# Edge records of a graph network: stored to DRAM in edge order, and scattered to their slots in chunks from the middle of the counts on

### Which function is being tuned?

```python
def _L0_gnn_ref(x, Ws_self, Ws_neigh, bs, src, dst):       # three layers
    deg = jax.ops.segment_sum(jnp.ones_like(dst, dtype=x.dtype), dst, num_segments=n)
    inv_deg = (1.0 / jnp.clip(deg, 1.0))[:, None]
    h = x
    for l in range(n_layers):
        neigh = jax.ops.segment_sum(h[src], dst, num_segments=n) * inv_deg
        h = h @ Ws_self[l] + neigh @ Ws_neigh[l] + bs[l]
        if l != n_layers - 1:
            h = jax.nn.relu(h)
    return h

def _L1_gnn_ref(x, idx_i, idx_j, f_ij, rcut_ij, r_ij, ...):
    # per edge: features f_ij (20), cutoff rcut_ij (1), direction u (3)
    u = r_ij / jnp.linalg.norm(r_ij, axis=-1, keepdims=True)
    h = shifted_softplus(f_ij @ Wf1 + bf1)
    W = (h @ Wf2 + bf2) * rcut_ij[:, None]
    # messages from xs[idx_j], xv[idx_j], u and W, summed over the edges of a node
    agg = jax.ops.segment_sum(x_ij, idx_i, num_segments=n)
    ...

x = _layernorm(x + _L0_gnn_ref(x, ..., src, dst))
x = _layernorm(x + _L1_gnn_ref(x, src, dst, edge_attr_20, edge_weight, edge_attr_3, ...))
```

### Which lines change?

SP stores each finished piece to a DRAM tensor `edge_rows` in edge order, after the load of block 6 of x. GpSimd waits for the three stores and for half of the groups to be counted (46 of 92), and then brings the records back in 17 chunks of ten tiles, in two halves of a buffer that lies over `key`, and scatters each tile from there. The waits for the pieces' scatters in VectorE and ScalarE become waits for the stores. The load of the slots waits for all scatters as before.

```diff
-    BATCH = 8
+    CHUNK = 10
...
+    edge_rows = nc.dram_tensor("edge_rows", (E, REC), F32, kind="Internal").ap()
...
-        key = sb("key", [EP, 4, ET])
+        key_home = sb("key", [EP, 4 * ET])
+        key = key_home[:, :].rearrange("p (i t) -> p i t", i=4)
         lo1, hi1, own_u, dst_u = (key[:, i, :] for i in range(4))
+        chunk_rows = key_home[:, 0:2 * CHUNK * REC].rearrange("p (h t c) -> p h t c", h=2, c=REC)
...
             for b in range(4, NB):
                 sp.wait_ge(s["h_turned"], b - 3)
                 load_x(b, b)
+                if b == 6:
+                    by_row = edge_rows.rearrange("(p t) c -> p (t c)", p=EP)
+                    sp.wait_ge(s["rec_padded"], 2 * len(PIECES))
+                    for i, (a, z) in enumerate(PIECES):
+                        sp.wait_ge(s["edge_copied"], 2 * i + 2)
+                        sp.wait_ge(s["dir_ready"], i + 1)
+                        sp.dma_start(by_row[:, a * REC:z * REC], pieces[i].rearrange("p t c -> p (t c)")
+                                     ).then_inc(s["rows_saved"], 16)
...
-            for i, (a, z) in enumerate(PIECES):
-                pool.wait_ge(s["edge_copied"], 2 * i + 2)
-                pool.wait_ge(s["dir_ready"], i + 1)
-                for t in range(a, z):
-                    half_done = scattered[i][(t - a) // BATCH % 2]
-                    if (t - a) % BATCH == 0:
-                        atleast(pool, half_done, 16 * BATCH * ((t - a) // BATCH // 2))
+            pool.wait_ge(s["rows_saved"], 16 * len(PIECES))
+            pool.wait_ge(s["group_counted"], G // 2)
+            by_row = edge_rows.rearrange("(p t) c -> p (t c)", p=EP)
+
+            def load_chunk(i):
+                atleast(pool, scattered[i % 2], 16 * CHUNK * (i // 2))
+                pool.dma_start(chunk_rows[:, i % 2, :, :].rearrange("p t c -> p (t c)"),
+                               by_row[:, i * CHUNK * REC:(i + 1) * CHUNK * REC]).then_inc(chunk_loaded[i % 2], 16)
+
+            load_chunk(0)
+            for i in range(ET // CHUNK):
+                if (i + 1) * CHUNK < ET:
+                    load_chunk(i + 1)
+                pool.wait_ge(chunk_loaded[i % 2], 16 * (i // 2 + 1))
+                for t in range(CHUNK):
                     pool.indirect_dma_start(
-                        out=slots[:, :], out_offset=bass.IndirectOffsetOnAxis(ap=row_i[:, t:t + 1], axis=0),
-                        in_=pieces[i][:, t - a, :], in_offset=None).then_inc(half_done, 16)
+                        out=slots[:, :], out_offset=bass.IndirectOffsetOnAxis(ap=row_i[:, i * CHUNK + t:i * CHUNK + t + 1], axis=0),
+                        in_=chunk_rows[:, i % 2, t, :], in_offset=None).then_inc(scattered[i % 2], 16)
...
-            for i in range(2):
-                all_scattered(act, i)
+            act.wait_ge(s["rows_saved"], 16 * len(PIECES))
...
-            all_scattered(dve, 0)
+            dve.wait_ge(s["rows_saved"], 16 * len(PIECES))
```

More of the change, by code:

```diff
@@ L87, in gnn_resnorm @@
     RING = 8
-    BATCH = 8
+    CHUNK = 10
+    assert ET % CHUNK == 0
     slots = nc.dram_tensor("edge_slots", (P * T, REC), F32, kind="Internal").ap()
+    edge_rows = nc.dram_tensor("edge_rows", (E, REC), F32, kind="Internal").ap()
     table = nc.dram_tensor("node_rows", (NP, D), F32, kind="Internal").ap()
@@ L144, in gnn_resnorm @@
         bucket_end = sb("bucket_end", [EP, NB + 1])
-        key = sb("key", [EP, 4, ET])
+        key_home = sb("key", [EP, 4 * ET])
+        key = key_home[:, :].rearrange("p (i t) -> p i t", i=4)
         lo1, hi1, own_u, dst_u = (key[:, i, :] for i in range(4))
+        chunk_rows = key_home[:, 0:2 * CHUNK * REC].rearrange("p (h t c) -> p h t c", h=2, c=REC)
+        assert 2 * CHUNK * REC <= 4 * ET
         R_AT = -(-nc.sbuf_base // 64) * 64
@@ L293, in gnn_resnorm @@
             "consts_made", "zeroed", "eps_made", "rounded", "sort_step", "src_raised", "dst_raised", "counts_ready", "blocks_known", "totals_ready",
-            "rec_padded", "edge_copied", "norm_sq",
+            "rec_padded", "edge_copied", "rows_saved", "norm_sq",
             "norm_ready", "dir_ready", "row_known", "key_ready", "spread_made", "lo_distance", "lo_batch", "placed", "slots_known", "at_zeroed",
@@ L350, in gnn_resnorm, with all_scattered @@
         PREPARED = 10
-        scattered = [[sem(f"scattered_{i}_{h}") for h in range(2)] for i in range(len(PIECES))]
-        def all_scattered(eng, i):
-            a, z = PIECES[i]
+        scattered = [sem(f"scattered_{h}") for h in range(2)]
+        chunk_loaded = [sem(f"chunk_loaded_{h}") for h in range(2)]
+        def all_scattered(eng):
             for h in range(2):
-                atleast(eng, scattered[i][h], 16 * sum(1 for t in range(z - a) if t // BATCH % 2 == h))
+                eng.wait_ge(scattered[h], 16 * CHUNK * len(range(h, ET // CHUNK, 2)))
         def lo_on_act(t):
@@ L422, in _ @@
             sp.wait_ge(s["dense_ready"], LAYERS * NB)
-            for i in range(len(PIECES)):
-                all_scattered(sp, i)
+            all_scattered(sp)
             for buf, w in ((rec[:, :], slot_rows), (wf2_raw[:, :], w_f2),
@@ L468, in _ @@
             pool.wait_ge(s["pads_written"], 16 * PAD_PARTS)
-            pool.wait_ge(s["rec_padded"], 2 * len(PIECES))
             pool.wait_ge(s["row_known"], 1)
-            for i, (a, z) in enumerate(PIECES):
-                pool.wait_ge(s["edge_copied"], 2 * i + 2)
-                pool.wait_ge(s["dir_ready"], i + 1)
-                for t in range(a, z):
-                    half_done = scattered[i][(t - a) // BATCH % 2]
-                    if (t - a) % BATCH == 0:
-                        atleast(pool, half_done, 16 * BATCH * ((t - a) // BATCH // 2))
+            pool.wait_ge(s["rows_saved"], 16 * len(PIECES))
[11 more added lines that the diff above has]
+                for t in range(CHUNK):
                     pool.indirect_dma_start(
-                        out=slots[:, :], out_offset=bass.IndirectOffsetOnAxis(ap=row_i[:, t:t + 1], axis=0),
-                        in_=pieces[i][:, t - a, :], in_offset=None).then_inc(half_done, 16)
+                        out=slots[:, :], out_offset=bass.IndirectOffsetOnAxis(ap=row_i[:, i * CHUNK + t:i * CHUNK + t + 1], axis=0),
+                        in_=chunk_rows[:, i % 2, t, :], in_offset=None).then_inc(scattered[i % 2], 16)
             pool.wait_ge(s["slots_known"], 3)
```

### What did one profiled run look like?

One profiled execution on the slowest core, in us unless ns is written; L12 is line 12 of the kernel. 1 busy time (PEld: TensorE's weight loads), 2 busy tenths in 40 slices (PEclk: granted clock), 3 DMA queues, 4 the chain that ended last, 5 costly groups with the idle time before them and its releaser, 6 DMA issues.

```text
span 1222.4 us, 21993 instructions
## 1 busy us (share of the span) xinstructions
PE 1130.9 (93%) x4560; PEld 718.9 (59%) x4561; DVE 897.9 (73%) x2268; ACT 749.1 (61%) x1738; POOL 599.8 (49%) x605
## 2 busy tenths in 40 slices
PE   1798889999999999999986999999999999999997
PEld 0465645555568778778874555555555555555557
DVE  9999986766644422233466988999899899998957
ACT  3555456666642221130036988888888888898876
POOL 2687788885000000000014677777777777777730
PEclk9989989999999999999987999999999999999999
DMA  7212111110001110010044777777778778787763
GB/s 255 68 34 48 12 13 11 11 12 8 0 3 35 43 35 2 1 43 28 25 176 119 166 189 180 181 189 182 181 185 186 179 187 185 182 190 180 179 138 109
DMA packets 49789, 126.92 MB, mean 104 GB/s; under 512 B 10125, under 2 KB 16597, under 8 KB 49485
## 3 DMA queue, kind: packets, MB, share of 16 engines
q0 software_dynamic: 33408, 99.40, 36.1%
q1 hardware_dynamic: 16330, 26.85, 6.4%
HBM read 66.88 MB, written 10.92 MB: 64 GB/s over the span
## 4 chain that ended last, share of the span: by engine, by line
PE 51%; DMA 13%; DVE 12%; issue 10%; POOL 7%; ACT 4%; POOLq 1%; ACTq 0%; DVEq 0%
DMA agg<-sums_sb 13%; PE ps L1347 11%; PE ps L1236 9%; PE ps L1304 9%; DVE spread L952 6%; PE ps L1311 6%; POOL hid L537 3%; PE ps L1435 3%; PE ps L1436 3%; PE ps L1422 3%; POOL rows L492 2%; PE ps L1255 1%; POOL rec_f L529 1%; PE ps L1227 1%; PE ps L1420 1%
## 5 line engine op out<-in xcount | busy, mean ns | idle before, releaser
L492 POOL DMA_INDIRECT rows<-node_rows,gather_idx x184 | 195.0, 1060 | 74.9 <-POOL gather_idx L487 36.7
L1422 PE MATMUL ps<-WF,hid 128*128 128x512 f32 x552 | 194.7, 461 | 0.0
L1436 PE MATMUL ps<-msg,hot 128*128 128x512 f32 x368 | 187.8, 592 | 0.0
L1435 PE MATMUL ps<-msg,hot 128*128 128x512 f32 x368 | 187.7, 591 | 0.0
L761 ACT ACTIVATE msg<-msg,rec 128x128 f32<-128x128 f32 x552 | 178.9, 387 | 5.4 <-DVE msg L1148 5.4
L663 ACT ACTIVATE AT_r<-ps 128x512 f32 (+1 forms) x276 | 125.3, 527 | 70.8 <-PE ps L1311 70.8
L541 POOL MEMSET agg<- 128x5120 f32 x1 | 4.4, 4366 | 325.7 <-PE ps L1236 325.7
L1347 PE MATMUL ps<-GN,AT_r 128*128 128x512 f32 x600 | 143.2, 393 | 3.5 <-DVE GN L935 3.5
L505 POOL DMA_DIRECT2D agg<-sums_sb x92 | 91.8, 998 | 90.9 <-DMA agg<-sums_sb 79.3
L1422 PEld LDWEIGHTS ps<-WF,hid 128*128 128x128 f32 x552 | 106.8, 194 | 43.1 <-issue 30.2
L478 POOL DMA_INDIRECT edge_slots<-erec_b,row_i x96 | 117.2, 1220 | 29.3 <-issue 29.3
(11 more groups left out here) (218 smaller groups left out, 2061.3 us busy)
## 6 DMA issues: line engine op xcount, KB each, us to landing
agg<-sums_sb POOLq DMA_DIRECT2D x92, 512.0 KB, 4.8
x_in<-in_x SPq DMA_DIRECT2D x18, 256.0 KB, 4.0
raw<-in_L_gnn_Ws_neigh SPq DMA_DIRECT2D x3, 1024.0 KB, 6.8
edge_slots<-pads SPq DMA_DIRECT2D x8, 368.0 KB, 10.0
rec<-edge_slots SPq DMA_DIRECT2D x1, 2944.0 KB, 10.0
rows<-node_rows,gather_idx POOLq DMA_INDIRECT x184, 3.7
node_rows<-TAB SPq DMA_DIRECT2D x10, 256.0 KB, 2.7
out<-X SPq DMA_DIRECT2D x9, 256.0 KB
```

The lines of the kernel that those rows point to most:

```text
L492: pool.indirect_dma_start(out=rows[:, h, k, :], out_offset=None, in_=table[:, :], in_offset=bass.IndirectOffsetOnAxis(ap=gather_idx[:, h, ...
L1422: last = mm(ps[:, 2 + k % 2, :], hid[:, h, h_part, k * P:(k + 1) * P], WF[:, w_part, :, :], start=False, stop=(j == 2))
L1435: mm(ps[:, bank, :], own, msg[:, k, M_SA:M_SA + 4, :], start=first, stop=last_k)
L1436: mm(ps[:, bank + 1, :], own, msg[:, k, M_SA + 4:M_ALL, :], start=first, stop=last_k).then_inc(s["edges_summed"], 1)
```

### What were the times without the change?

| what | us |
|---|---|
| median of three runs | 1224.06 |
| the profiled execution's own time | 1224.09 |
| its span | 1222.4 |
| TensorE matmul busy | 1130.9 (93%) |
| VectorE busy | 897.9 (73%) |
| ScalarE busy | 749.1 (61%) |
| GpSimd busy | 599.8 (49%) |
| scatters, first and last start | 37.8 and 296.1 |
| one-hots of the counts (line 1017), first and last start | 156.8 and 344.4 |

### What was expected?

The prediction took VectorE to bound placement and TensorE the counts. It summed 1224.1 - 6.5 (placement without scatters) + 0.5 (scatters under the layers) = 1218.1 us, predicting 1218 us, range 1212.5 to 1223.5 us.

### Faster or slower?

New time over old: 0.9952, so close to no change.

The changed kernel took 1218.5 us, the median of five runs (1217.1 to 1218.85), against 1224.06 us for the kernel before (five runs, 1222.48 to 1225.96): a ratio of 0.9952 with a 95% interval of 0.9938 to 0.9967. Run once more, beside two experiments on another occasion, it took 1215.13 us against 1224.59 us, 0.9925 (0.9904 to 0.9947). The profiled execution spans 1216.8 us, 5.6 us less than before.

A forecast was written before the change was run, and what follows sets the result against it.

The forecast's parts named there:

- VectorE sets the pace of placement, and TensorE that of the counts: Until about 152 us VectorE is busy 23.05 of 24 us; from there to 350 us TensorE 24.1 of 25 us.
- About 0.12 us of VectorE for each of 77 scatters, 7 to 9.5 us, of which 6.5 us come through: In placement, removing about 77 scatters frees 7 to 9.5 us of VectorE time; 6.5 us shorten the kernel.
- The 0.09 us read in the counts: In the counts, VectorE takes 17.46 us beside 17 scatters and 15.93 us beside none: 0.09 us for each scatter.
- The store to DRAM costs nothing: The store of 2.7 MB at 60 to 85 us, where the DMA share is 0.26 or less, costs nothing.
- The scatters under the layers cost 0.5 us: Under the layers VectorE is the limit only at the turns between passes: 0.5 us lost.
- The scatters end near 566 us, with 57 us to spare: Scatters begin near 252 us and end near 566 us; GpSimd's next work begins near 623 us, 57 us spare.
- 2.6 us of landing and 1 us of issue: Each of 17 chunks adds a landing of 2.6 us and about 1 us of issue to the scatters, 61 us.
- The feared late load of the slots: Chunks cost 10 us or more each, scatters outlast the layers, kernel ends near 1240 us; slower at all: chance 0.11.
- The end moves with placement: At the kernel's end, placement's 6.5 us gain less 0.5 us lost under the layers comes through: 1224.1 to 1218.1 us.

### Why was the prediction right?

The main cause of the outcome is that GpSimd's scatters slowed VectorE while VectorE set the pace of placement. With the scatters gone a block of 17 tiles takes 10.75 us instead of 11.30, placement ends 6.9 us earlier, and nothing is given back under counts and layers. The mechanism of the forecast was right; that its 1218 us came so near (1218.5 and 1215.1 us measured) is in part luck, as terms that were too large and terms that it did not have made up for each other. It rested on these steps:

- **VectorE sets the pace of placement, and TensorE that of the counts: right.** With all scatters and the waits for them left out of the old kernel, the counts began at 149.7 us instead of 156.8 us, and the kernel took 1216.1 us against 1224.6 us. In the counts of the changed kernel, ahead of its scatters, VectorE is busy for 15.9 of 25 us, with the scatters of before it was 17.5 us, and TensorE gets 109 instructions through in either.
- **About 0.12 us of VectorE for each of 77 scatters, 7 to 9.5 us, of which 6.5 us come through: the sum was near, its terms were not.** This is the step that was mis-sized. A block loses 0.55 us with 7.6 scatters beside it (11.30 us at 1.49 us each), which is 0.073 us a scatter and 5.6 us for 77. The 0.09 us read in the counts was nearer than the 0.12 us to which it was scaled up by VectorE's busy share. The other 1.3 us or so is a term that the forecast did not have: stretches of 3.4 us in which TensorE was granted 1.2 instead of 2.4 GHz, in four of nine blocks before and three after, each block with one 1.4 to 1.7 us longer. It varies, as the unaltered changed kernel had two in its second profile, so that part of the gain moves from one execution to the next; over all executions the mean granted clock was higher with the change (0.982 to 0.986 against 0.977 to 0.982), so this term may in part be the change's own, which is not shown.
- **The store to DRAM costs nothing: right.** The changed kernel, with its stores, and the old one without scatters or stores both have plain blocks of 10.75 us. Even 76 further writes of 125 rows of 128 bytes, issued by SP at about the scatters' rate, left them at 10.74 us.
- **The scatters under the layers cost 0.5 us: too much, it was nothing.** From the first one-hot of the counts to the end of the layers it is 466.1 or 466.2 us in all eight profiles: with scatters in its first part, in its second part, or in none of it.
- **The scatters end near 566 us, with 57 us to spare: right in kind, chunks dearer than they are.** The last one starts at 543.7 us, and 71.1 us of idling follow. 169 distances of 1.49 us are 252 us of the 292 us from the first start to the last, so each of 16 further chunks cost 2.5 us instead of 3.6: 1.7 us of waiting for the scatters out of its half of the buffer, and the issue of the load. The forecast had put 2.6 us of landing and 1 us of issue. The feared late load of the slots stayed far off.
- **The end moves with placement: nearly.** In the first profile the layers ended 7.0 us earlier and the program 5.6 us earlier, as the messages (the 46 edge groups) lasted 520.8 us instead of 518.5. The second profile of the same kernel had 519.3 us, and which part of such a difference belongs to a kernel was not settled.

The mechanism was tested from both sides. Starting the scatters half way through placement, straight from the pieces, gave blocks of 10.74 us ahead of their start and 11.2 to 11.5 us behind it, and 1220.2 us against 1223.4 us. What slows VectorE is GpSimd at work and not the bytes that move: small writes of the same size, issued by SP, cost nothing (1216.9 us). Three subtractions on GpSimd for every two tiles, with no DMA, took a block to 14.0 to 15.2 us and the kernel to 1248.5 us. In both cases it is the instructions from SBUF to SBUF that grow: a `lo_hot` of 0.24 us takes up to 0.68 us beside scatters and 0.44 us in the median beside subtractions. The Trainium skill, in "Advanced Engine Details and Errata", section "Mode Summary", says that VectorE's second SBUF port is shared with GpSimd, and that two-port instructions and GpSimd's interfere; that fits the split of GN, which reads PSUM and kept its 0.68 us beside both. Whether the slowed instructions use the second port, and so whether the port is the cause, no run here shows. The Trainium skill's page "DMA: Bandwidth & Descriptors", section "SWDGE vs HWDGE vs iDMA", adds that GpSimd writes its descriptors to rings in SBUF, and that DMAs issued from SP never take that path. The run with small writes from SP agrees (10.74 us a block); that the ring writes are what slows VectorE beside a scatter was not tried by itself.

One trap of the two traces is worth knowing. The counts seem to gain another 1.3 us in their first 20 us, and the first pass with the neighbours' weights seems to lose 1.3 us. Both are the place of one low-clock stretch. Windows of the kernel before (PEclk is the third number from the end):

```profile
156.00:160.00 4.00, 2.28 (x7) 1.13 (x8) 3.86 (x12) 0.72 (x1) 3.29 (x3) 0.59 0.12 17
160.00:164.00 4.00, 4.00 (x14) 2.16 (x13) 4.00 (x13) 1.37 (x4) 3.18 (x3) 0.55 0.14 15
...
405.00:409.00 4.00, 4.00 (x20) 3.12 (x18) 1.14 (x3) 1.12 (x2) 0.00 (x0) 1.00 0.00 0
```

And of the changed kernel:

```profile
150.00:154.00 4.00, 3.27 (x10) 1.72 (x11) 4.00 (x13) 0.33 (x2) 0.00 (x0) 0.59 0.03 8
154.00:158.00 4.00, 3.93 (x20) 2.18 (x21) 4.00 (x14) 2.73 (x7) 0.00 (x0) 0.98 0.00 0
403.00:407.00 4.00, 4.00 (x14) 3.18 (x13) 2.53 (x3) 2.56 (x3) 3.35 (x3) 0.57 0.33 78
```

Before, one stretch of 6.8 us lies at the start of the counts. After, 3.4 us lie there and 3.4 us behind the pause between two passes at 403 us. The sum is the same, and so are the 466 us. A look at that pass alone would have blamed the scatters under the layers. The old kernel without any scatter has its low stretch at the same place (its clock is 0.50 from 403 to 406 us).

### What carries over to other kernels?

Where VectorE sets the pace with SBUF-to-SBUF instructions, GpSimd's work beside it is not free: read from the trace what VectorE does per tile with and without it, and put that work where TensorE sets the pace. Buffers that stand in the way can be freed with a store to DRAM and small chunked loads, if the later stage has time to spare; starting half way got part of the gain (3.2 us) with one wait and no store. Before a difference of 1 to 3 us is given to an edit, look where TensorE's low-clock stretches fall, and run the same kernel twice. Read VectorE's pace from the distances between starts and not from one instruction's duration.

### What did the runs show of the hardware?

- A scatter of 125 rows (1.19 us of GpSimd) cost VectorE 0.07 us. GpSimd's subtractions of 128x128 values cost it much more: 3.3 us in a block of 14.05 us with about 12.2 us of GpSimd (20.8 of 24 us busy), or about 0.27 us for each microsecond, against 0.06 us for a microsecond of scatter. VectorE's split with its source in PSUM kept 0.68 us beside either.
- 76 DMAs of 15.6 KB in 128-byte rows, issued by SP during placement, did not change VectorE's pace (10.74 us a block), though each of its instructions was recorded some 60 ns longer (a `spread` 373 instead of 314 ns in the median), from a cause that is not shown.
- TensorE's low-clock stretches lasted 3.4 us, in places 6.8 us, and came in different blocks in two executions of the same kernel. In placement there were two or three beside no scatters and four in the kernel before, and a block with one was 1.3 to 1.7 us longer, though VectorE and not TensorE sets the pace there. With GpSimd at its subtractions every block had one, and VectorE was still busy for 24.00 of 24 us in the window shown.
